# Local layers' softmax: eight exponentials from the score banks in place of three passes

## Chip, cores and metric

The kernel runs on the 8 NeuronCores of one Trainium2 chip, one launch, no exchange between the cores. The metric is device time of the slowest core, in microseconds (us); the smaller the better.

## What is computed

One transformer block over 2048 tokens of width 128, conditioned by a vector that gives scales, shifts and gates. First a global causal attention with 16 heads of 64, then, on the result, a stack of 6 local layers. Each local layer shifts half of the channels by one token, projects to queries, keys and values, normalises queries and keys, turns them (rotary), attends inside a window, projects back, and adds a gated feed-forward part. The part that matters here is the softmax of a local layer:

```python
sim = einsum('bhwie,bhwje->bhwij', bq, bk2) * QK_SCALE
sim = where(mask, -finfo.max, sim)       # a window of 32 keys back
attn = softmax(sim, -1)
out = einsum('bhwij,bhwje->bhwie', attn, bv2)
```

## The kernel before

Each core owns 256 tokens and computes the halo that the six layers need on its own. The program has two parts: the causal attention (until about 600 us) and the local layers, in `windowed_layers`. Within a part every engine runs its own list of instructions in order. The order comes from one list of steps, `STEPS2`, that all engines walk through, each issuing its own share of a step; semaphores hold an engine where it needs another's result. So a late step on one engine holds all that is queued behind it there.

A local layer l has two halves s of the token range, and each half two groups g of 8 heads: a phase p = (l, s, g). The queries of a phase lie in 1 to 3 blocks; most have 2 blocks of 66 to 96 queries, against 32 keys more (98 to 128). There are 50 blocks j. In a block all eight heads go together: 96 x 1024 scores stand in two PSUM banks (`score_banks`), one pair of banks for all blocks. For each block the list has these steps, spread over 5 slots:

- `scores`: TensorE puts the mask into the banks (an identity matmul, L1232) and adds queries times keys (L1237).
- `max`: VectorE takes the negated maximum of each head (L1366), then subtracts it from the scores and writes the result to `probs` in SBUF (L1370).
- `values`: TensorE projects the values (L1216), ScalarE copies them out (L1142).
- `weigh` of two blocks earlier: TensorE applies probabilities to values (L1259), ScalarE copies out (L1153).
- `exp`: ScalarE takes the exponential of `probs` in place (L1136).
- `turn` of the block before, in two halves of four heads: TensorE transposes (L1246), ScalarE copies to `probsT` (L1161). The second half needs the bank that the first copy frees.
- `divide`: VectorE sums the exponentials (L1376) and takes the reciprocal (L1380), GpSimd multiplies (L1100).

Between these steps the list puts pieces of two other streams. The tile stream makes queries and keys of later phases, eight tiles a phase: two projections on TensorE (L1201), the square on ScalarE (L1116), two rotary products on VectorE (L1349, which also wait for the square), their sum on GpSimd (L1092), sums of squares on TensorE (L1208), logarithm and exponential for the norm on ScalarE (L1124, L1129), the scaling on VectorE (L1358). The feed-forward stream follows the last block of a half: output projection (L1271, added at L1389), layer norm, three gate pieces (L1297, L1423), Gelu with a table load before and after (L1179, L1180), product (L1429), and `down` (L1306), which writes the layer's output `xa` (L1436). The tiles of the next layer need that output.

`probs` has 3 buffers (`PROB_BUFFERS`), `negmax`, `den` and `rden` have 2, two PSUM pairs hold tiles. The eight heads' sums lie in `den`, one column a head.

Of the kernel before, what the change touches and what calls it, by code (L numbers as in the profile page):

```python
# [13 lines left out]
ALU = mybir.AluOpType  # L14
ACT = mybir.ActivationFunctionType
AX = mybir.AxisListType
# [738 lines left out]
HEADS_AT_ONCE = HEADS // 2  # L755
# [9 lines left out]
PROB_BUFFERS = 3  # L765
# [161 lines left out]
def windowed_layers(nc, io, keep):  # L927

    with ExitStack() as ctx:
# [3 lines left out]
        def sem(name):  # L933
            return ctx.enter_context(nc.semaphore(name))
# [4 lines left out]
        score_banks = ps[:, 4:6, :]  # L939
# [25 lines left out]
        probs = sb("probs", [BQ, PROB_BUFFERS, HEADS_AT_ONCE, BK])  # L965
        probsT = sb("probsT", [BK, 2, HEADS_AT_ONCE, BQ])
        negmax, den, rden = (sb(n, [BQ, 2, HEADS_AT_ONCE]) for n in ("negmax", "den", "rden_l"))
# [9 lines left out]
        pair_free, side_free = ([sem(f"{n}{u}") for u in range(2)] for n in ("pair_free", "side_free"))  # L977
        squared, added = sem("squared"), sem("added")
        rnorm_ready, rescaled = sem("rnorm_ready"), sem("rescaled")
        scores_full, lowered, probs_ready = sem("scores_full_l"), sem("lowered"), sem("probs_ready")  # L980
        max_done, den_ready = sem("max_done"), sem("den_ready")
        rden_ready, divided = sem("rden_ready_l"), sem("divided")
        turned_full, probsT_ready = sem("turned_full"), sem("probsT_ready")
        weighed, aoT_ready, xb_ready = sem("weighed"), sem("aoT_ready"), sem("xb_ready")
# [118 lines left out]
        @block.scalar  # L1103
        def _(act):
            act.nop().then_inc(rnorm_ready, 1)
            act.nop().then_inc(aoT_ready, 1)
            act.nop().then_inc(probsT_ready, 1)

            act.wait_ge(setup, 1)
            nc.scalar.preload_act_table_set(EXP_LN)  # L1110
            for n, (kind, *args) in STEPS2:
                if kind == "project":
                    p, i = args
                    cols = tile_cols(p, i)[1]
                    act.wait_ge(pair_full, n["pair"] + 1)
                    nc.scalar.activation(square[:, tile_no(p, i) % TILE_BUFFERS, 0:cols], left(n["pair"]), ACT.Square).then_inc(squared, 1)  # L1116
                elif kind == "squares":

                    p, i = args
                    use, t = n["side"], tile_no(p, i)  # L1120
                    cols = tile_cols(p, i)[1]
                    act.wait_ge(side_full, use + 1)
                    act.wait_ge(rnorm_ready, t + 1)
                    nc.scalar.activation(logs[:, 0:cols], side(use)[:, 0:cols], ACT.Ln, scale=2.0 ** NORM_SHIFT, bias=lncols[:, 1:2])\  # L1124
                        .then_inc(side_free[use % 2], 1)
                    act.wait_ge(side_free[use % 2], use // 2 + 1)
                    if t >= TILE_BUFFERS:
                        act.wait_ge(rescaled, t - TILE_BUFFERS + 1)
                    nc.scalar.activation(rnorm[:, tile_no(p, i) % TILE_BUFFERS, 0:cols], logs[:, 0:cols], ACT.Exp, scale=-0.5, bias=lncols[:, 2:3])\  # L1129
                        .then_inc(rnorm_ready, 1)  # L1130
                elif kind == "exp":
                    j, = args
                    _, queries, keys = block_cols(j)
                    act.wait_ge(lowered, j + 1)
                    buf = probs[0:queries, j % PROB_BUFFERS, :, 0:keys]
                    nc.scalar.activation(buf, buf, ACT.Exp).then_inc(probs_ready, 1)  # L1136
                elif kind == "values":
                    j, = args
                    keys = block_cols(j)[2]
                    act.wait_ge(side_full, n["side"] + 1)  # L1140
                    act.wait_ge(weighed, j + 1)
                    nc.scalar.activation(vb[0:keys, j % PROB_BUFFERS, :], side(n["side"])[0:keys, :], ACT.Copy)\  # L1142
                        .then_inc(side_free[n["side"] % 2], 1)
                elif kind == "weigh":
                    j, = args
                    p = ITEMS2[j][0]
                    g = PHASES[p][2]
                    q0, queries, _ = block_cols(j)
                    act.wait_ge(weighed, j + 1 + 3)
                    if p >= 2 and ITEMS2[j][1] == 0:  # L1150

                        act.wait_ge(xb_ready, p - 1)
                    nc.scalar.activation(aoT[:, g, :, q0:q0 + queries],  # L1153
                                         sum_bank[:, 0:4 * queries].rearrange("p (c q) -> p c q", c=4), ACT.Copy).then_inc(aoT_ready, 1)
                elif kind == "turn":
                    j, f = args
                    _, queries, keys = block_cols(j)
                    act.wait_ge(turned_full, 2 * j + f + 1)

                    act.wait_ge(weighed, j + 2)  # L1160
                    nc.scalar.activation(probsT[0:keys, j % 2, 4 * f:4 * f + 4, 0:queries],  # L1161
                                         turned_bank[0:keys, 0:4 * queries].rearrange("p (h q) -> p h q", h=4),
                                         ACT.Copy).then_inc(probsT_ready, 1)
                elif kind == "mean":
                    ln, w = n["ln"], places(*args)[1]
                    act.wait_ge(center_ready, ln + 1)
                    act.wait_ge(xn_ready, ln + 1)
                    nc.scalar.activation(csquare[:, 0:w], center[:, 0:w], ACT.Square).then_inc(csquare_ready, 1)
                elif kind == "variance":
                    use, w = n["side"], places(*args)[1]  # L1170
                    act.wait_ge(side_full, use + 1)
                    nc.scalar.activation(rstd[:, 0:w], side(use)[:, 0:w], ACT.Ln, bias=lncols[:, 0:1]).then_inc(side_free[use % 2], 1)
                    act.wait_ge(side_free[use % 2], use // 2 + 1)
                    nc.scalar.activation(rstd[:, 0:w], rstd[:, 0:w], ACT.Exp, scale=-0.5).then_inc(rstd_ready, 1)
                elif kind == "gelu":
                    w = places(*args)[1]
                    for use in range(n["pair"] - len(HID_TILES), n["pair"]):
                        act.wait_ge(pair_free[use % 2], use // 2 + 1)
                    nc.scalar.activation(gelu[:, :, 0:w], gelu[:, :, 0:w], ACT.Gelu).then_inc(gelu_ready, 1)  # L1179
                    nc.scalar.preload_act_table_set(EXP_LN)  # L1180

        @block.tensor
        def _(pe):
# [3 lines left out]
            for n, (kind, *args) in STEPS2:  # L1187
                if kind == "project":
                    p, i = args
# [13 lines left out]
                elif kind == "squares":  # L1203
                    p, i = args
# [4 lines left out]
                elif kind == "values":  # L1209
                    j, = args  # L1210
                    l, s, g = PHASES[ITEMS2[j][0]]
                    q0, _, keys = block_cols(j)
# [6 lines left out]
                elif kind == "scores":  # L1219
                    j, = args  # L1220
                    p, k = ITEMS2[j]
                    q0, queries, keys = block_cols(j)
# [3 lines left out]

                        pe.wait_ge(rescaled, tile_no(p, TILES))
                    if j:
                        pe.wait_ge(lowered, j)
                    banks = score_banks.rearrange("p r (h k) -> p r h k", h=4)  # L1230
                    for r in range(2):
                        nc.tensor.matmul(banks[0:queries, r, :, 0:keys], identb2[0:queries, 0:queries],  # L1232
# [7 lines left out]
                elif kind == "turn":  # L1240
                    j, f = args
                    _, queries, keys = block_cols(j)
# [6 lines left out]
                elif kind == "weigh":  # L1249
                    j, = args  # L1250
                    _, queries, keys = block_cols(j)
# [11 lines left out]
                elif kind == "output":  # L1263
                    p, = args
# [46 lines left out]
        def _(v):  # L1311
# [23 lines left out]
            for n, (kind, *args) in STEPS2:  # L1335
                if kind == "project":
                    p, i = args
# [9 lines left out]
                    for r, src in ((0, left), (1, right)):  # L1347
                        k = 2 * (i % 2) + r
# [4 lines left out]
                elif kind == "rescale":  # L1353
                    p, i = args
# [5 lines left out]
                elif kind == "max":  # L1360

                    j, = args
                    _, queries, keys = block_cols(j)
                    scores = score_banks.rearrange("p a (h k) -> p (a h) k", h=4)[0:queries, :, 0:keys]
                    v.wait_ge(scores_full, j + 1)
                    nc.vector.tensor_reduce(negmax[0:queries, j % 2, :], scores, AX.X, ALU.max, negate=True).then_inc(max_done, 1)  # L1366
                    v.wait_ge(max_done, j + 1)
                    if j >= PROB_BUFFERS:
                        v.wait_ge(turned_full, 2 * (j - PROB_BUFFERS + 1))
                    nc.vector.tensor_tensor(probs[0:queries, j % PROB_BUFFERS, :, 0:keys], scores, negmax[0:queries, j % 2, :].unsqueeze(2)  # L1370
                                            .to_broadcast([queries, HEADS_AT_ONCE, keys]), ALU.add).then_inc(lowered, 1)
                elif kind == "divide":
                    j, = args
                    _, queries, keys = block_cols(j)
                    v.wait_ge(probs_ready, j + 1)
                    nc.vector.tensor_reduce(den[0:queries, j % 2, :], probs[0:queries, j % PROB_BUFFERS, :, 0:keys], AX.X, ALU.add)\  # L1376
                        .then_inc(den_ready, 1)
                    v.wait_ge(den_ready, j + 1)
                    v.wait_ge(divided, j + 1)
                    nc.vector.reciprocal(rden[0:queries, j % 2, :], den[0:queries, j % 2, :]).then_inc(rden_ready, 1)  # L1380
                elif kind == "output":
                    p, = args
# [219 lines left out]
```

## Time and profile before

| | us |
|---|---|
| median of 3 runs | 1261.7 |
| the runs | 1261.06, 1261.70, 1269.52 |
| span of the profiled execution, slowest core | 1259.7 |
| spans of its cores | 1245.7 to 1259.7 |

The profiled execution has no time of its own on record beside its span. A span counts from the first to the last instruction of a core, a run's time what lies around it too. All rows below are of core 0, the slowest of that execution. Busy time is what an engine spends in its instructions; matmuls are pipelined, and a busy TensorE need not be at its peak. PE is TensorE, PEld its weight loads, DVE VectorE, ACT ScalarE, POOL GpSimd.

### The profile page before, as it was taken

The numbers are of one execution on the slowest core, as the hardware profiler recorded it, in microseconds if no ns is written. First come the engines' busy times: TensorE is split into PE (matmuls) and PEld (weight loads), VectorE is DVE, ScalarE is ACT, GpSimd is POOL, SyncE is SP. The second block draws the span as 40 slices with busy tenths as digits, with TensorE's granted clock in tenths as the row PEclk, the third lists the DMA queues.
The fourth block names the chain that finished last, engine by engine and source line by source line (L and its number), as shares of the span: only waits on it lengthen the run. The fifth ranks groups of instructions, "written<-read, shape, count | busy, mean of one in ns | idle before, by whom it ended". The sixth has DMA issues, their size and how long they took to land. (4 is left out here: it accounts for less than half of the span.)

```text
span 1259.7 us, 17590 instructions; the slowest of 8 cores (1245.7 to 1259.7 us)
## 1 busy us (share of the span) xinstructions
PE 1070.3 (85%) x5604; PEld 667.1 (53%) x5604; DVE 816.2 (65%) x1418; ACT 596.0 (47%) x1256; POOL 459.4 (36%) x466
## 2 busy tenths in 40 slices
PE   6679988999899989996788898888888888887775
PEld 3334434444444345442566676676666666675654
DVE  2843674467547664663568687878877877865572
ACT  4412332333333233333566576676566666753552
POOL 1213463355534463454334143332332332422230
PEclk9856897898889788997889899999999989977795
DMA  6093006230633053503200003001201200300000
GB/s 186 1 196 63 1 9 133 55 63 1 126 63 63 1 109 80 149 18 109 67 1 1 1 2 118 2 1 56 63 1 31 89 1 8 112 1 1 1 2 5
DMA packets 28122, 62.52 MB, mean 50 GB/s; under 512 B 6432, under 2 KB 15870, under 8 KB 23294
## 3 DMA queue, kind: packets, MB, share of 16 engines
q1 hardware_dynamic: 28032, 61.40, 19.7%
q8 instruction: 47, 0.77, 0.2%
q14 instruction: 43, 0.35, 0.1%
HBM read 29.79 MB, written 0.13 MB: 24 GB/s over the span
## 5 line engine op out<-in xcount | busy, mean ns | idle before, releaser
L423 ACT ACTIVATE pt<-ps 128x460 f32<-128x460 f32 (+3 forms) x256 | 129.6, 521 | 317.0 <-PE ps L547 251.4
L349 POOL TENSOR_TENSOR keysum<-pt,keysum 128x460 f32<-128x460 f32 (+3 forms) x160 | 182.3, 1140 | 141.9 <-ACT pt L423 129.7
L661 DVE TENSOR_REDUCE mpart<-ps 128x1 f32<-128x1024 f32 (+3 forms) x128 | 143.2, 1122 | 130.5 <-PE ps L521 83.8
L1092 POOL TENSOR_TENSOR rot<-parts 128x192 f32<-128x192 f32 (+6 forms) x192 | 113.3, 593 | 255.9 <-DVE parts L1349 127.6
L1349 DVE SCALAR_TENSOR_TENSOR parts<-ps,qkcols,shared_c 128x224 f32<-128x224 f32 (+12 forms) x384 | 140.4, 411 | 97.6 <-ACT square L1116 85.9
L1100 POOL TENSOR_TENSOR probs<-probs,rden_l 96x1024 f32<-96x1024 f32 (+4 forms) x50 | 86.7, 1735 | 180.4 <-DVE rden_l L1380 180.4
L1201 PE MATMUL ps<-xa,shared_b 128*128 128x224 f32 (+12 forms) x384 | 111.1, 374 | 37.9 <-DVE parts L1349 18.8
L546 PE MATMUL ps<-qx,kx 128*128 128x460 f32 (+3 forms) x256 | 128.3, 501 | 17.1 <-DVE qm L672 15.4
L565 PE MATMUL ps<-pt,vv 128*64 128x460 f32 (+3 forms) x512 | 138.3, 611 | 0.0
L546 PEld LDWEIGHTS ps<-qx,kx 128*128 128x128 f32 x256 | 55.0, 215 | 130.4 <-issue 94.3
L521 PE MATMUL ps<-kx,qx 64*128 64x512 f32 (+3 forms) x256 | 96.7, 464 | 14.8 <-ACT rden L440 7.1
L1208 PE MATMUL ps<-square,pairones 128*128 128x224 f32 (+12 forms) x384 | 104.0, 355 | 2.7 <-DVEq L1392 1.1
L1201 PE MATMUL ps<-xa,shared_a 128*128 128x224 f32 (+12 forms) x384 | 103.5, 354 | 0.0
L547 PE MATMUL ps<-qm,km 66*128 66x460 f32 (+3 forms) x256 | 102.7, 401 | 0.0
L1201 PEld LDWEIGHTS ps<-xa,shared_b 128*128 128x128 f32 x384 | 70.8, 211 | 57.5 <-DVE parts L1349 31.4
L1129 ACT ACTIVATE rnorm<-logs,lncols 128x192 f32<-128x192 f32 (+6 forms) x192 | 87.2, 454 | 9.0 <-DVE qk L1358 2.9
L1116 ACT ACTIVATE square<-ps 128x192 f32<-128x192 f32 (+6 forms) x192 | 61.5, 320 | 51.7 <-PE ps L1201 49.7
L1358 DVE SCALAR_TENSOR_TENSOR qk<-rnorm,rot 128x192 f32<-128x192 f32 (+6 forms) x192 | 82.4, 450 | 4.5 <-ACT rnorm L1129 3.0
L1124 ACT ACTIVATE logs<-ps,lncols 128x192 f32<-128x192 f32 (+6 forms) x192 | 80.2, 417 | 7.5 <-PE ps L1208 4.5
L1208 PEld LDWEIGHTS ps<-square,pairones 128*128 128x128 f32 x384 | 70.0, 204 | 21.0 <-issue 12.7
L1201 PEld LDWEIGHTS ps<-xa,shared_a 128*128 128x128 f32 x384 | 75.5, 211 | 1.8
L521 PEld LDWEIGHTS ps<-kx,qx 64*128 64x128 f32 x256 | 42.9, 208 | 57.0 <-issue 49.3
(148 smaller groups left out, 1771.3 us busy)
## 6 DMA issues: line engine op xcount, KB each, us to landing
kx<-shared_a SPq DMA_DIRECT2D x32, 256.0 KB, 3.4
kx<-shared_b SPq DMA_DIRECT2D x32, 256.0 KB, 3.6
km<-shared_a SPq DMA_DIRECT2D x32, 256.0 KB, 4.0
shared_b<-in_Wqkv SPq DMA_DIRECT2D x6, 1024.0 KB, 6.7
shared_a<-in_turned SPq DMA_DIRECT2D x6, 1024.0 KB, 9.7
qx<-shared_c SPq DMA_DIRECT2D x64, 64.0 KB, 3.4
wv_l<-in_Wqkv SPq DMA_DIRECT2D x6, 512.0 KB, 10.8
wo_l<-in_Wo SPq DMA_DIRECT2D x6, 512.0 KB, 12.6
```

The lines of the kernel that those rows point to most:

```text
L349: nc.gpsimd.tensor_tensor(out, new, old, ALU.mult if first else ALU.add).then_inc(summed[False], 1)
L423: nc.scalar.activation(pt[:, (KB * n + kb) % PT_BUFFERS, q], score_bank(x)[:, q], ACT.Exp, scale=DH ** -0.5).then_inc(pt_ready, 1)
L521: mm = nc.tensor.matmul(slot(n)[:, c0 - k0:c1 - k0], qx[u][0:DH, i * P:(i + 1) * P], kx[u][0:DH, c0:c1], start=True, stop=c1 < keys)
L546: nc.tensor.matmul(bank[:, q0:CH], kx[u][:, keys], qx[u][:, q0:CH], start=True, stop=False)
L547: mm = nc.tensor.matmul(bank[:, q0:CH], km[u][:, keys], qm[u][:, q0:CH], start=False, stop=not own)
L565: nc.tensor.matmul(out_bank(h)[DH * half:DH * half + DH, q], vv[:, b, h % GROUP, :], pt[:, (KB * h + b) % PT_BUFFERS, q], start=b < 2, sto ...
L661: nc.vector.tensor_reduce(mpart[:, h % 2, i, k:k + 1], slot(n)[:, 0:k1 - k0], AX.X, ALU.max)\
L1092: nc.gpsimd.tensor_tensor(rot[:, tile_no(p, i) % TILE_BUFFERS, 0:cols], parts[:, t % TILE_BUFFERS, 0, 0:cols], parts[:, t % TILE_BUFFERS, ...
L1129: nc.scalar.activation(rnorm[:, tile_no(p, i) % TILE_BUFFERS, 0:cols], logs[:, 0:cols], ACT.Exp, scale=-0.5, bias=lncols[:, 2:3])\
L1201: mm = nc.tensor.matmul(out(use), w[:, l % 2, f:f + P], xa[l % 2][:, c0:c0 + cols], start=True, stop=True)
L1208: nc.tensor.matmul(side(n["side"])[:, 0:cols], pairones[:], square[:, tile_no(p, i) % TILE_BUFFERS, 0:cols], start=True, stop=True).then_i ...
L1349: ins = nc.vector.scalar_tensor_tensor(out=parts[:, t % TILE_BUFFERS, r, 0:cols], in0=src(use), scalar=qkcols[:, l % 2, k:k + 1], in1=tabl ...
```

## The change

In a local layer's softmax ScalarE now reads the scores from the banks itself, one activation a head, with the head's negated maximum as bias and with an accumulated output that collects the head's sum into its column of `den`. VectorE's subtraction into `probs` and VectorE's sum are gone, and with them the semaphores `lowered` and `den_ready`. The exponential waits for the maximum; the next scores wait for the exponentials; the waits that keep a `probs` buffer and a `den` column until they are read go to ScalarE.

```diff
                 elif kind == "exp":
                     j, = args
                     _, queries, keys = block_cols(j)
-                    act.wait_ge(lowered, j + 1)
-                    buf = probs[0:queries, j % PROB_BUFFERS, :, 0:keys]
-                    nc.scalar.activation(buf, buf, ACT.Exp).then_inc(probs_ready, 1)
+                    act.wait_ge(max_done, j + 1)
+                    if j >= PROB_BUFFERS:
+                        act.wait_ge(turned_full, 2 * (j - PROB_BUFFERS + 1))
+                    if j >= 2:
+                        act.wait_ge(rden_ready, j - 1)
+                    scores = score_banks.rearrange("p a (h k) -> p (a h) k", h=4)
+                    for h in range(HEADS_AT_ONCE):
+                        ins = nc.scalar.activation(probs[0:queries, j % PROB_BUFFERS, h, 0:keys], scores[0:queries, h, 0:keys], ACT.Exp,
+                                                   bias=negmax[0:queries, j % 2, h:h + 1], accum_out=den[0:queries, j % 2, h:h + 1])
+                    ins.then_inc(probs_ready, 1)
...
                     if j:
-                        pe.wait_ge(lowered, j)
+                        pe.wait_ge(probs_ready, j)
...
                     nc.vector.tensor_reduce(negmax[0:queries, j % 2, :], scores, AX.X, ALU.max, negate=True).then_inc(max_done, 1)
-                    v.wait_ge(max_done, j + 1)
-                    if j >= PROB_BUFFERS:
-                        v.wait_ge(turned_full, 2 * (j - PROB_BUFFERS + 1))
-                    nc.vector.tensor_tensor(probs[0:queries, j % PROB_BUFFERS, :, 0:keys], scores, negmax[0:queries, j % 2, :].unsqueeze(2)
-                                            .to_broadcast([queries, HEADS_AT_ONCE, keys]), ALU.add).then_inc(lowered, 1)
                 elif kind == "divide":
                     j, = args
                     _, queries, keys = block_cols(j)
                     v.wait_ge(probs_ready, j + 1)
-                    nc.vector.tensor_reduce(den[0:queries, j % 2, :], probs[0:queries, j % PROB_BUFFERS, :, 0:keys], AX.X, ALU.add)\
-                        .then_inc(den_ready, 1)
-                    v.wait_ge(den_ready, j + 1)
                     v.wait_ge(divided, j + 1)
```

## Rows read from the trace of the kernel before

**Rows 1.** The head of the profile's page.

```profile
span 1259.7 us, 17590 instructions; the slowest of 8 cores (1245.7 to 1259.7 us)
```

**Rows 2.** Stretches: length, busy time of PE, PEld, DVE, ACT, POOL; PE clock, DMA.

```profile
600.00:1240.00 640.00, 533.42 (x3783) 414.53 (x3781) 465.40 (x974) 388.79 (x891) 199.62 (x242) 0.91 0.09 26
951.00:998.00 47.00, 39.88 (x310) 31.52 (x308) 37.20 (x80) 32.13 (x74) 15.46 (x20) 1.00 0.26 79
```

**Rows 3.** Waits, 600 to 1240: who, for whom; us in total, times, longest.

```profile
ACT probs L1136 <- DVE probs L1370: 33.5, 23, 2.5
...
PE ps L1201 <- DVE parts L1349: 18.8, 19, 1.8
PE ps L1246 <- ACT probsT L1161: 17.5, 20, 3.8
```

**Rows 4.** Groups by line, 600 to 1240: busy us, mean ns | idle before, releasers.

```profile
L1370 DVE TENSOR_TENSOR probs<-ps,negmax 96x1024 f32<-96x1024 f32 (+4 forms) x50 | 56.0, 1120 | 1.7
L1366 DVE TENSOR_REDUCE negmax<-ps 96x8 f32<-96x1024 f32 (+4 forms) x50 | 55.6, 1111 | 10.2 <-PE ps L1237 10.0
L1376 DVE TENSOR_REDUCE den<-probs 96x8 f32<-96x1024 f32 (+4 forms) x50 | 55.5, 1109 | 2.9
L1136 ACT ACTIVATE probs<-probs 96x1024 f32<-96x1024 f32 (+4 forms) x50 | 48.6, 971 | 33.6 <-DVE probs L1370 33.5
```

**Rows 5.** ScalarE's groups, shapes apart, 600 to 1240.

```profile
L1124 ACT ACTIVATE logs<-ps,lncols 128x224 f32<-128x224 f32 x48 | 21.3, 444 | 2.5 <-PE ps L1208 1.6
...
L1124 ACT ACTIVATE logs<-ps,lncols 128x66 f32<-128x66 f32 x8 | 2.5, 316 | 0.5
```

**Rows 6.** ScalarE's groups before 600 us, the shortest activation.

```profile
L368 ACT ACTIVATE ccol<-ccol 128x1 f32<-128x1 f32 x1 | 0.2, 203 | 8.4 <-DMA cols<-in_beta 8.4
```

**Rows 7.** In order of time, blocks A and B: start, us, engine, instruction [idle before].

```profile
954.44 0.87 ACT L1136 ACTIVATE probs<-probs 68x800 f32<-68x800 f32 x1 [1.15 <-DVE probs L1370]
...
962.26 0.87 ACT L1136 ACTIVATE probs<-probs 68x800 f32<-68x800 f32 x1
...
963.04 0.39 ACT L1161 ACTIVATE probsT<-ps 100x272 f32<-100x272 f32 x1
...
964.69 1.28 ACT L1179 ACT_TABLE_LOAD   x1 [0.20 <-DVE hidden L1423]
```

**Rows 8.** In order of time, block C and the first tile after it.

```profile
968.47 0.39 ACT L1153 ACTIVATE aoT_l<-ps 128x272 f32<-128x272 f32 x1
968.86 0.99 DVE L1370 TENSOR_TENSOR probs<-ps,negmax 68x800 f32<-68x800 f32 x1
...
969.77 0.84 DVE L1436 SCALAR_TENSOR_TENSOR xa<-ps,ffcols,xb 64x192 f32<-64x192 f32 x2
969.88 0.87 ACT L1136 ACTIVATE probs<-probs 68x800 f32<-68x800 f32 x1 [1.02 <-DVE probs L1370]
...
971.62 0.33 ACT L1116 ACTIVATE square<-ps 128x192 f32<-128x192 f32 x1 [0.59 <-PE ps L1201]
```

**Rows 9.** In order of time, the sum of block C in the dense stream.

```profile
983.65 0.98 DVE L1376 TENSOR_REDUCE den<-probs 68x8 f32<-68x800 f32 x1
...
985.70 0.59 PE L1201 MATMUL ps<-xa,shared_b 128*128 128x192 f32 x2 [1.75 <-DVE parts L1349]
```

**Rows 10.** In order of time, block D and what is queued behind it.

```profile
992.23 1.04 ACT L1136 ACTIVATE probs<-probs 96x1024 f32<-96x1024 f32 x1
...
994.03 0.34 ACT L1116 ACTIVATE square<-ps 128x224 f32<-128x224 f32 x1
...
994.26 0.39 ACT L1161 ACTIVATE probsT<-ps 100x272 f32<-100x272 f32 x1
...
994.79 0.42 PE L1246 MATMUL ps<-ident,probs 68*100 68x68 f32 x4 [0.31 <-ACT probsT L1161]
```

**Rows 11.** In order of time, the first tile after another layer's output, and a later one.

```profile
824.41 0.83 PE L1201 MATMUL ps<-xa,shared_b 128*128 128x168 f32 x2 [1.78 <-DVE xa L1329]
...
847.36 0.45 PE L1201 MATMUL ps<-xa,shared_b 128*128 128x168 f32 x2
```

More of the change, by code:

```diff
@@ L979, in windowed_layers @@
         rnorm_ready, rescaled = sem("rnorm_ready"), sem("rescaled")
-        scores_full, lowered, probs_ready = sem("scores_full_l"), sem("lowered"), sem("probs_ready")
-        max_done, den_ready = sem("max_done"), sem("den_ready")
+        scores_full, probs_ready = sem("scores_full_l"), sem("probs_ready")
+        max_done = sem("max_done")
         rden_ready, divided = sem("rden_ready_l"), sem("divided")
```

## Prediction

> **What bounds the kernel now.** I read the busy times by stretch first, then the table of waits, then the groups by line, and last the instructions in order of time for one half of one local layer. The profiled span is 1259.7 us [rows 1]; the local layers take its second half, and only there is anything changed. In the 640 us from 600 to 1240 TensorE is busy 533, VectorE 465, ScalarE 389 and GpSimd 200 [rows 2]: no engine is full, TensorE leads, and the three in-order queues hold one another up. In the 47 us of one layer half (951 to 998) it is the same picture: 39.9, 37.2 and 32.1 [rows 2]. Such a half handles four blocks of eight heads, here called A, B, C and D after the order in which their scores come (A's exponential stands at 954.44, B's at 962.26, C's at 969.88, D's at 992.23 [rows 7, 8, 10]). Between C and D, and again after D, lies the dense stream of projection tiles for the next phases, in which a tile needs TensorE, ScalarE and VectorE one after the other and none of them runs far ahead.
>
> TensorE's waits are spread over many causes; the two largest that this change can touch are 18.8 us for the rotary products on VectorE (19 times) and 17.5 us for ScalarE's copies of transposed probabilities (20 times) [rows 3]. And in 23 of the 50 blocks ScalarE stood idle until VectorE's subtraction was done, 33.5 us in all; in the other 27 it came to the exponential straight from other work [rows 3]. That split decides the forecast: where ScalarE was idle, a longer step that can start earlier costs little; where it was not, each added microsecond lands on what is queued behind.
>
> **The change, part by part.** *Removed from VectorE:* per block one subtraction (mean 1.120 us) and one sum (1.109 us) [rows 4], together 2.23 us, over 50 blocks 111 us. That takes VectorE from 465 to some 354 us in the stretch. The maximum (1.111 us) and the small reciprocal stay.
>
> *Put on ScalarE:* in place of one exponential of 0.971 us [rows 4], eight. The nearest row to one of them is the logarithm of the tiles, which also reads the score memory's kind of bank (PSUM) and takes a column as bias: 316 ns for 66 columns, 444 ns for 224 [rows 5], so 0.81 ns a column, 366 ns for 128 keys and 344 ns for 100. Instructions that follow each other at once overlap: the square at 994.03 lasts 0.34 us, and the copy behind it starts at 994.26, 0.11 before its end [rows 10]. So without any price for collecting the sums, eight take 8 x 0.26 + 0.1 = 2.2 us. No row shows a collected sum on ScalarE. Its lower bound is nothing; a gain I exclude, since the sum is added work. For the other end I take the shortest activation there is, one column in 203 ns [rows 6], as a separate step after each exponential with no overlap at all: 8 x (0.366 + 0.203) = 4.55 us. I take the same short step with the usual overlap, 0.10 us a head, since all neighbouring rows on this engine do overlap: 8 x 0.37 + 0.1 = 3.05 us for 128 keys, 2.85 for 100. ScalarE gains about 2 us a block and goes from 389 to some 490 us: the loads of VectorE and ScalarE change places.
>
> The Trainium skill ("ScalarE: Activation LUTs", What ACT_TABLE_LOAD costs) has a rule that speaks against splitting: an activation with a column as bias pays a fixed 280 ns beside 0.833 ns an element, of which a follower hides 93 ns. By it eight heads of 128 keys take 2.45 us, a fifth of a microsecond more than the rows give, and the forecast would be about 4 us later; the trace's 366 ns is 5% under the page's 387, so I stay with the rows.
>
> *The waits that move.* The exponential now waits for the maximum instead of the subtraction. The scores of the next block wait for the end of the exponentials instead of the subtraction; they come a block later in TensorE's queue, behind the transposes, and the score banks are free by then in all four blocks, so this costs nothing. If no other work stood between (as in the last blocks), TensorE would wait some 2 us longer there. The wait for the probability buffer and the one for the reciprocal two blocks back go to ScalarE; both are for things done a block earlier and cost nothing.
>
> Now what stands behind each exponential in ScalarE's queue, block by block.
>
> A: the exponential starts after 1.15 us of idle time that the subtraction ended [rows 7]. It can start that much earlier and ends about 1 us later than now; behind it is a copy of transposed probabilities that TensorE needs for its second four transposes, but TensorE has the mean of the layer norm to do first. I count 0.
>
> B: no idle time before it [rows 7]. It ends 1.7 us later (2.85 - 0.87, less some 0.3 for an earlier start), and so the copy at 963.04 and, after it, the table load at 964.69 [rows 7] with the Gelu come some 1.4 us later. On VectorE the missing subtraction of C (0.99 us at 968.86), which stands ahead of the layer's output at 969.77 [rows 8], gives most of this back to the path. Net 0.1, counted as 0.
>
> C: ScalarE's queue is now delayed from B on and has no idle time left in it: the copy that stood at 968.47 ends at about 970.2 instead of 968.9, eight exponentials run to 973.0, and the first square of the dense stream starts at 973.3 where it stood at 971.62 [rows 8]. TensorE and VectorE both need that square. +1.7 us.
>
> In the dense stream: the sum at 983.65 (0.98 us) stands ahead of rotary products for which TensorE waits 1.75 us at 985.70 [rows 9]. Without it and its semaphore: -1.05 us. The other such sum of the half has no wait of TensorE behind it; I give it -0.15.
>
> D: the exponential at 992.23 (1.04 us) follows other work with no gap [rows 10], so the missing subtraction brings no earlier start. 3.05 - 1.04 = +2.0 us for the square at 994.03 and the copy at 994.26, for which TensorE already waits 0.31 us with its transposes at 994.79 [rows 10]. TensorE has no other work that it may take out of turn.
>
> Sum of a half: 1.7 - 1.05 - 0.15 + 2.0 = +2.5 us. Of four blocks two waited for the subtraction and two did not, as the 23 and 27 of the whole stage; the half stands for it. There are twelve halves; in the last one no tiles are queued behind, and 1.12 + 0.97 + 1.11 = 3.2 us in a chain become 3.05: nothing. Eleven halves x 2.5 = +27.5 us. The profiled execution's span of 1259.7 lies 2.0 us under the median of 1261.7, which is start and end around it; I take those as unchanged. 1261.7 + 27.5 = 1289.2 us. With the bounds of the eight exponentials (2.2 and 4.55 us), C and D each move by -0.85 or +1.5: 0.8 or 5.5 us a half, +9 or +60 us, 1271 to 1322.
>
> **The rivals.** *Faster:* VectorE is what paces the stage, and the exponentials hide in ScalarE's idle time. For it: ScalarE is idle 251 of 640 us [rows 2], 33.5 of them directly because of the subtraction, and TensorE's largest wait is for VectorE [rows 3]. Against it: idle time of ScalarE lies mostly where no exponential is queued, and 27 blocks have none ahead of them. It decides if ScalarE's delay in C and D is taken up before TensorE needs the squares. Then C and D cost nothing, the sums' 1.2 us a half stay, and half of the idle 33.5 us comes back besides: 11 x 1.2 + 17 = 30 us less, 1232 us; part of it, 1245. Chance 0.19.
>
> *No change:* the delay in D is taken up by the dense stream, C's is not. 11 x (1.7 - 1.2) = 5.5 us, 1267 us. Chance 0.23.
>
> *Slower still:* TensorE's longer stands lower its clock. After the 1.78 us wait at 824.41 two matmuls of 168 columns take 0.83 us, the same two at 847.36 take 0.45 [rows 11]; that is the 1.2 GHz level against 2.4 for some 3 us. If ahead of the dense stream every half met this, some four pairs of matmuls at +0.4 us would add 1.6 us, 11 x 1.6 = 18 us, 1307 us. Beside that row stands the Trainium skill's rule that idleness of TensorE lowers its clock and activity restores it ("TensorE: Matmul & The Clock Gate", Part 1: The HAM clock gate). Chance 0.10. *The sums are collected in a way that keeps the exponentials apart* (the upper bound): 1322 us. Chance 0.06.
>
> **How the numbers follow.** The forecast has 0.42. A measurement of this kernel can hardly tell less than 1% (12.6 us) from no change. Slower by more than that are the forecast and the two last rivals: 0.58. Within it: 0.23. Faster: 0.19. The range goes up to the upper bound, 1322, and below the even case to 1248, which leaves out most of the faster rival and little above, near 2 in 10. The forecast's own range is 1271 to 1322.
>
> **What would show it.** In the changed profile: 400 exponentials of 0.34 to 0.37 us, from the first to the last of a block 2.8 to 3.1 us; if a block takes under 2.4 or over 4, the price of the sums was off. ScalarE at 480 to 495 us and VectorE near 354 in the local stretch. TensorE's wait for the copies of transposed probabilities well above 17.5 us, that for the rotary products well under 18.8. The first square of the dense stream over 1.5 us later after the layer's output than now. The forecast is wrong if ScalarE shows idle time straight ahead of most exponentials (then VectorE's maximum still sets the start), or if TensorE's waits for ScalarE don't grow by about 40 us.

## The result, and the profile after

The changed kernel took 1294.1 us in the median of five runs against 1267.9 for five runs of the kernel before in the same session. Runs that a lower clock of some cores lengthened, as one of these five (1345 us, 0.82 to 0.83 on four cores), are left out of all ratios. The ratio is 1.022, with a 95% interval in brackets [1.0177, 1.0262], which on 1261.7 us is +28 us (22 to 33). The forecast was 1289.2, +27.5.

The profile below is the page of core 0, the core that the rows of before are from: span, then busy time and count by engine over the whole span. (The words on the slowest core in its first line belong to the range of all cores; in this execution core 5 was the slowest.)

```profile
span 1287.6 us, 18241 instructions; the slowest of 8 cores (1272.7 to 1293.7 us)
...
PE 1077.3 (84%) x5604; PEld 668.4 (52%) x5604; DVE 690.7 (54%) x1318; ACT 682.4 (53%) x2006; POOL 459.1 (36%) x466
```

Core 0's span grew from 1259.7 [rows 1] to 1287.6, by 27.9. Over the span VectorE fell from 816.2 to 690.7 us and ScalarE rose from 596.0 to 682.4. TensorE, with the same 5604 matmuls, stayed within 7 us. The change moved load as it says, freed more on VectorE than it put on ScalarE, and lost time.

The mean granted clock of core 0 over the whole span is 0.879 against 0.877, but that takes in the causal attention, which is unchanged. I took the local layers alone, from the first score matmul to the end, from the traces of all eight cores, and the median over the cores. The stage grew from 642.1 to 670.0 us. TensorE's idle time in it grew from 115.7 to 134.4. Its busy time, for the same matmuls, grew from 526.8 to 534.7, at a granted clock of 0.894 in place of 0.904 (mean over its busy time; the records show only 1.0, which is 2.4 GHz, and 0.5, which is 1.2). So of the 28 us some 19 are longer waits, and 8 are matmuls at a lower clock.

The same stretch as [rows 2] (length, busy time of PE, PEld, DVE, ACT, POOL, clock, DMA). It holds 48 of the 50 blocks now, since all of it takes longer.

```profile
600.00:1240.00 640.00, 523.02 (x3638) 402.22 (x3638) 333.96 (x857) 461.08 (x1594) 195.58 (x240) 0.91 0.08 28
```

The waits of that stretch, to be read beside [rows 3] (who, for whom; us in total, times, longest):

```profile
DVE parts L1356 <- ACT square L1116: 141.8, 112, 3.6
...
PE ps L1253 <- ACT probsT L1168: 53.9, 29, 4.0
...
PE ps L1208 <- DVE parts L1356: 14.1, 23, 1.9
```

Three things are to be seen. TensorE's wait for the copies of transposed probabilities tripled, 17.5 to 53.9 us, while that for the rotary products fell only from 18.8 to 14.1. Summed over all of its rows for ScalarE, TensorE waited 35.6 us before and 73.4 now; for VectorE 66.3 before and 41.8 now. And VectorE itself now waits 141.8 us for ScalarE's squares, where it waited 85.9: of the 111 us of passes that left it, half became a wait for the engine that was loaded instead. ScalarE's wait ahead of the exponential, 33.5 us, is gone from the list.

The groups of the exponential, shapes apart, which answer to [rows 4] (busy us, mean ns | idle before):

```profile
L1141 ACT ACTIVATE probs<-ps,negmax 96x128 f32<-96x128 f32 x176 | 61.1, 367 | 0.1
L1141 ACT ACTIVATION_READ_ACCUMULATOR probs<-ps,negmax 96x1 f32 x176 | 36.8, 209 | 0.0
L1141 ACT ACTIVATE probs<-ps,negmax 68x100 f32<-68x100 f32 x80 | 25.9, 343 | 0.0
```

The collected sum is an instruction of its own, 209 ns behind each exponential. How it stands in time is seen in block D, the same block as in [rows 10] (start, us, engine, instruction [idle before]):

```profile
1016.62 0.35 ACT L1141 ACTIVATE probs<-ps,negmax 96x128 f32<-96x128 f32 x1
...
1016.87 0.20 ACT L1141 ACTIVATION_READ_ACCUMULATOR probs<-ps,negmax 96x1 f32 x1
...
1016.96 0.36 ACT L1141 ACTIVATE probs<-ps,negmax 96x128 f32<-96x128 f32 x1
...
1019.26 0.22 ACT L1141 ACTIVATION_READ_ACCUMULATOR probs<-ps,negmax 96x1 f32 x1
1019.36 0.47 ACT L1124 ACTIVATE logs<-ps,lncols 128x224 f32<-128x224 f32 x1
...
1020.24 0.34 ACT L1116 ACTIVATE square<-ps 128x224 f32<-128x224 f32 x1
1020.48 0.39 ACT L1168 ACTIVATE probsT<-ps 100x272 f32<-100x272 f32 x1
...
1020.67 0.81 DVE L1356 SCALAR_TENSOR_TENSOR parts<-ps,qkcols,shared_c 128x224 f32<-128x224 f32 x2 [3.21 <-ACT square L1116]
...
1021.01 0.41 PE L1253 MATMUL ps<-ident,probs 68*100 68x68 f32 x4 [2.13 <-ACT probsT L1168]
```

The run of eight lasts from 1016.62 to 1019.48, 2.86 us; the next exponential starts 0.34 us after the one before. It has no idle time ahead of it. Behind it stand the same square and copy as in [rows 10], and TensorE's wait at the transposes is 2.13 us in place of 0.31: +1.82, which is 2.86 less the 1.04 of the single exponential to the hundredth. VectorE stands 3.21 us at the same place for the square.

The other place that the forecast named is the first square of the dense stream, which stood 1.85 us after the start of the layer's output (969.77 and 971.62 in [rows 8]):

```profile
994.11 0.34 ACT L1141 ACTIVATE probs<-ps,negmax 68x100 f32<-68x100 f32 x1
994.16 0.85 DVE L1435 SCALAR_TENSOR_TENSOR xa<-ps,ffcols,xb 64x192 f32<-64x192 f32 x2 [0.44 <-PE ps L1313]
...
996.94 0.60 ACT L1116 ACTIVATE square<-ps 128x192 f32<-128x192 f32 x2
...
997.49 0.74 DVE L1356 SCALAR_TENSOR_TENSOR parts<-ps,qkcols,shared_c 128x192 f32<-128x192 f32 x2 [2.48 <-ACT square L1116]
```

Now it is 2.78 us: 0.93 later, not the 1.5 or more that was forecast. The exponentials start 0.05 us ahead of the layer's output, where the single one started 0.11 behind it, and the 0.59 us for which ScalarE stood idle ahead of that square [rows 8] are used up; so not all of the longer run reaches the square.

To see where the 28 us lie, I took from the traces of all eight cores the time from the first score matmul of one block to that of the next (of the last block: to the end), and of each the median over the cores. After less before, in us:

| stretch | halves | measured | forecast |
|---|---|---|---|
| layer 0 (blocks 0 to 9) | 2 | +6.6 | 5.0 |
| layer 1 (10 to 19) | 2 | +10.7 | 5.0 |
| layers 2 to 4 (20 to 43) | 6 | +6.5 | 15.0 |
| layer 5 (44 to 49) | 2 | +5.5 | 2.5 |
| all | 12 | +29.3 | 27.5 |

Within layers 2 to 4, by kind of block (means of six): D +2.45 (forecast +2.0), A -0.67 (0), B +0.78 (0), C with the dense stream -1.48 (+0.5). Their sum is +1.1 a half where +2.5 was forecast.

### The profile page after: what moved, and what is told of

It reads as the page before. It is cut to its first block and busy times, and to the rows that moved or that the text cites. A ratio compares the mean times of both kernels' runs of the same rounds, so it can differ in the third digit from the quotient of the medians.

```text
span 1293.7 us, 18241 instructions; the slowest of 8 cores (1272.7 to 1293.7 us)
## 1 busy us (share of the span) xinstructions
PE 1084.8 (84%) x5604; PEld 674.2 (52%) x5604; DVE 690.3 (53%) x1318; ACT 683.2 (53%) x2006; POOL 459.1 (35%) x466
## 5 line engine op out<-in xcount | busy, mean ns | idle before, releaser
L1100 POOL TENSOR_TENSOR probs<-probs,rden_l 96x1024 f32<-96x1024 f32 (+4 forms) x50 | 86.8, 1736 | 166.1 <-DVE rden_l L1379 166.1
L1141 ACT ACTIVATE probs<-ps,negmax 96x128 f32<-96x128 f32 (+4 forms) x400 | 134.8, 357 | 0.1
L1208 PE MATMUL ps<-xa,shared_b 128*128 128x224 f32 (+12 forms) x384 | 111.6, 375 | 26.1 <-DVE parts L1356 14.1
L1215 PE MATMUL ps<-square,pairones 128*128 128x224 f32 (+12 forms) x384 | 107.4, 365 | 8.1 <-ACT square L1116 3.5
L1253 PE MATMUL ps<-ident,probs 96*128 96x96 f32 (+4 forms) x400 | 48.9, 247 | 60.0 <-ACT probsT L1168 58.6
L1365 DVE SCALAR_TENSOR_TENSOR qk<-rnorm,rot 128x192 f32<-128x192 f32 (+6 forms) x192 | 78.3, 426 | 16.0 <-ACT rnorm L1129 14.9
L1141 ACT ACTIVATION_READ_ACCUMULATOR probs<-ps,negmax 96x1 f32 (+4 forms) x400 | 83.6, 209 | 0.0
## 6 DMA issues: line engine op xcount, KB each, us to landing
wv_l<-in_Wqkv SPq DMA_DIRECT2D x6, 512.0 KB, 10.7
```

The source lines that it names most:

```text
L1141: ins = nc.scalar.activation(probs[0:queries, j % PROB_BUFFERS, h, 0:keys], scores[0:queries, h, 0:keys], ACT.Exp, bias=negmax[0:queries, ...
L1208: mm = nc.tensor.matmul(out(use), w[:, l % 2, f:f + P], xa[l % 2][:, c0:c0 + cols], start=True, stop=True)
L1215: nc.tensor.matmul(side(n["side"])[:, 0:cols], pairones[:], square[:, tile_no(p, i) % TILE_BUFFERS, 0:cols], start=True, stop=True).then_i ...
```

## The experiments

Two theories stood first. Theory 1, the forecast's: eight exponentials in place of one hold up what is queued behind them on ScalarE, and VectorE's freed time pays little. Theory 2: the split itself costs little, the collected sums are what costs. All ratios are to the kernel before; us are the ratio on 1261.7.

**Each side by itself.** e1 keeps the eight exponentials with bias and gives the sum back to VectorE. Against the change:

```diff
...
-   bias=negmax[0:queries, j % 2, h:h + 1], accum_out=den[0:queries, j % 2, h:h + 1])
+   bias=negmax[0:queries, j % 2, h:h + 1])
...
+   nc.vector.tensor_reduce(den[0:queries, j % 2, :], probs[0:queries, j % PROB_BUFFERS, :, 0:keys], AX.X, ALU.add)\
+       .then_inc(den_ready, 1)
+   v.wait_ge(den_ready, j + 1)
```

> Eight exponentials from the banks with the maximum as bias, but without collected sums: VectorE's sum over a block (1.11 us) is back. Theory 1 (ScalarE's longer unbroken step holds the tile work and the transposes behind it): the step is 2.2 us instead of 2.8, so some 22 exposed steps give back 0.6 us each, 13 us, and VectorE's sum takes the same 13 us again; ratio to the kernel before 1.015 to 1.028, no better than the change. Theory 2 (collecting the sums is what costs): near the kernel before, 1.00 to 1.01.

Measured 1.0021 [1.0001, 1.0042], +3 us. That is Theory 2's number. Without the sums a run takes 2.15 us for 128 keys, by the timeline of this kernel's core 0:

```profile
992.68 2.15 ACT L1141 ACTIVATE probs<-ps,negmax 96x128 f32<-96x128 f32 x8 [0.61 <-DVE negmax L1373]
```

So collecting adds 0.71 us to a run, 0.09 a head. What e1 can't tell is whether the split is cheap, or dear and paid for by the subtraction that left VectorE. The next kernels price each side with the other unchanged.

e2 takes VectorE's two passes away and leaves ScalarE one exponential, straight from the banks. It leaves out the subtraction of the maximum and the sums, which are set to one. Against the change:

```diff
...
-   for h in range(HEADS_AT_ONCE):
...
+   nc.scalar.activation(probs[0:queries, j % PROB_BUFFERS, :, 0:keys], scores[0:queries, :, 0:keys], ACT.Exp, scale=2.0 ** -7)\
+       .then_inc(probs_ready, 1)
...
+   nc.vector.memset(den[:], 1.0)
```

> VectorE's two passes gone as in the change, but ScalarE keeps one exponential a block, read from the banks with a fixed scale; the maximum is still taken but not subtracted, and the sums are ones, so the softmax is left out in part. It shows what VectorE's freed 2.23 us a block are worth alone. Theory 1: some 13 to 20 us, ratio 0.984 to 0.991. Rival (VectorE paces the stage): 30 us or more, 0.976 or less.

Measured 0.9539 [0.9494, 0.9584], -58 us. Theory 1's number missed by far, and the rival's (VectorE paces the stage, 30 us or more) came out. VectorE's freed time is worth 58 us when ScalarE doesn't pay for it. TensorE's wait for the copies fell from 17.5 to 9.7 us in the same stretch.

e3 does the opposite: it leaves VectorE as before and puts the eight exponentials and their sums on ScalarE beside it, with a column of zeros as bias. Against before:

```diff
...
-   nc.scalar.activation(buf, buf, ACT.Exp).then_inc(probs_ready, 1)
+   for h in range(HEADS_AT_ONCE):
+       ins = nc.scalar.activation(buf[:, h, :], buf[:, h, :], ACT.Exp, bias=zero[0:queries, 0:1], accum_out=spare[0:queries, j % 2, h:h + 1])
+   ins.then_inc(probs_ready, 1)
...
```

> The kernel before with all of VectorE's passes, but ScalarE's one exponential replaced by eight in place, with a column of zeros as bias and sums collected into a spare tile that nothing reads: the cost on ScalarE alone. Theory 1: VectorE's gain and ScalarE's cost add up to the change's 28 us, so 40 to 48 us here, ratio 1.030 to 1.040. If the two engines' loads interact (the burst is exposed only because VectorE is no longer in the way), less, 1.02 or under.

Measured 1.063 [1.0588, 1.0672], +80 us, where 40 to 48 were expected. TensorE's wait for the copies is 72.1 us.

e9 leaves out VectorE's sum alone, so that the softmax is not normalised. Against before:

```diff
...
+   nc.vector.memset(den[:], 1.0)
...
-   nc.vector.tensor_reduce(den[0:queries, j % 2, :], probs[0:queries, j % PROB_BUFFERS, :, 0:keys], AX.X, ALU.add)\
-       .then_inc(den_ready, 1)
-   v.wait_ge(den_ready, j + 1)
```

> The kernel before with VectorE's sum of the exponentials left out (the sums are ones, so the softmax is not normalised); everything else as before. With both passes gone and one exponential the gain was 58 us. If the two passes are worth alike, about 29 us here, ratio 0.977. If the subtraction is the dear one, because the exponential and all behind it wait for it, under 15 us, 0.988 or more; then ScalarE's collecting costs about 25 us more than that.

Measured 0.9651 [0.9604, 0.9697], -44 us: more than expected of it. Taking the subtraction away as well (e2) brings only 14 more.

e12 is e3 without the collected sums. Against e3:

```diff
...
-   ACT.Exp, bias=zero[0:queries, 0:1], accum_out=spare[0:queries, j % 2, h:h + 1])
+   ACT.Exp, bias=zero[0:queries, 0:1])
```

> The kernel before with the one exponential split into eight in place, a column of zeros as bias, no sums collected, all passes of VectorE kept: the price of the split alone. If the earlier results add up (eight with sums 80 us, the change's sums against VectorE's 25 us, VectorE's sum 44 us): 11 to 20 us, ratio 1.009 to 1.016. If the split is the dear part and the collecting is cheap: 1.035 or more.

Measured 1.0348 [1.0301, 1.0395], +44 us. So the split is dear, and Theory 2 falls although its number for e1 came out. From e12 to e1 the subtraction leaves VectorE and the exponentials move from `probs` to the banks: -41 us. The move itself makes a run shorter, 2.43 to 2.15 us for 128 keys; here is a run in e12:

```profile
1043.26 2.43 ACT L1138 ACTIVATE probs<-probs,zero 96x128 f32<-96x128 f32 x8
```

If a microsecond of the run is worth no more than one, that is at most 0.28 x 50 = 14 us, so the subtraction beside eight exponentials is worth 27 to 41.

The prices so far: the split +44, at most 14 less from the banks; collecting +36 (e3 less e12), which is 50 blocks x 0.72 us, about what it adds to a run; the first pass that leaves VectorE -44 (e9) or -27 to -41 (e12 to e1); the second -14 (e9 to e2), or -11 (e1 to the change is +25, less the 36 of collecting). Both sides together, -58 and +66 to +80, give +8 to +22, and the change measured +28: most of it is the sum of two large opposite terms. The intervals of e2, e3 and the change, 5 to 6 us to either side each, could hold a good part of the 6 to 20 us that are left; that the two sides cost something by meeting is not shown.

These prices hold more than waits. The table has the local layers as above (us, medians over the cores, from the trace of each kernel; the clock is the granted one while TensorE is busy):

| kernel | stage | TensorE idle | TensorE busy | clock |
|---|---|---|---|---|
| before | 642.1 | 115.7 | 526.8 | 0.904 |
| the change | 670.0 | 134.4 | 534.7 | 0.894 |
| e9, sum left out | 598.3 | 91.2 | 507.1 | 0.940 |
| e2, both passes left out | 584.0 | 82.4 | 501.8 | 0.951 |
| e12, eight without sums | 684.9 | 151.9 | 533.8 | 0.897 |
| e3, eight with sums | 725.5 | 169.7 | 555.8 | 0.862 |
| e1, eight from the banks, VectorE sums | 649.4 | 128.3 | 521.1 | 0.922 |

Busy time times clock is 476 to 480 us in every row, so the matmuls are the same and the differences in busy time are the clock's. Of e9's gain 25 us are shorter waits and 20 are clock, of e2's 33 and 25; of e3's loss 54 are waits and 29 are clock, of e12's 36 and 7. The same is seen on core 0 (600 to 1240 us, e9 and e3, to be read beside [rows 2]): 134 and 146 ns a matmul, 141 before.

```profile
600.00:1240.00 640.00, 503.56 (x3762) 390.77 (x3762) 390.76 (x917) 381.94 (x874) 193.33 (x234) 0.94 0.07 24
```

```profile
600.00:1240.00 640.00, 499.66 (x3413) 380.64 (x3414) 417.25 (x886) 448.85 (x1502) 181.97 (x222) 0.89 0.09 30
```

Why e1 has a higher clock than the kernel before, with more idle time, is not shown; its traced execution is one of its longer ones, 7 us above the kernel before in the stage where all its runs give 3.

Leaving out the sum also shortens two other steps of VectorE, the scaling in the layer norm (L1405) and the product behind the Gelu (L1429). In the kernel before, on all cores, 80 of 96 of each ran beside GpSimd's product (L1100), and took 1354 and 1240 ns in the mean; the other 16 took 352 and 758. In e9, where GpSimd's product starts earlier (8.3 us after the block's first score matmul in place of 9.9, median of layers 2 to 4), they take 497 and 705 ns in the mean of all. TensorE's waits for the product and for the layer norm's output fall from 20.7 to 13.0 us on core 0, so up to 8 of e9's 44 us go with this and not with the sum's own time in VectorE's queue.

That the second pass brings so little goes with VectorE's wait for ScalarE's squares (600 to 1240 us). When the first pass leaves, it doesn't rise: 85.9 to 76.0 (before to e9), 111.0 to 110.3 (e12 to e1). When the second leaves, it does: 76.0 to 91.0 (e9 to e2), 110.3 to 141.8 (e1 to the change). So with the second pass gone VectorE comes to the tiles early and stands. That this is the whole reason is argued, not shown.

**Can the run on ScalarE be made to hurt less?** e4 issues the eight in two runs of four, the second a slot later in ScalarE's order. Against the change:

```diff
...
-   steps.append(("exp", j))
-elif place == 2 and turned < j:
-   turn(0)
+   steps.append(("exp", j, 0))
+elif place == 2:
+   steps.append(("exp", j, 1))
+   if turned < j:
+       turn(0)
...
```

> The change, with the eight exponentials in two runs of four, the second one slot later in the list, so that tile work stands between them in ScalarE's queue; the work is the same. Theory 1 in its narrow form (an unbroken run of 2.8 us is more than TensorE's two tiles ahead can cover): a third to a half of the loss returns, ratio 1.008 to 1.015. If only the sum of ScalarE's work counts: 1.022 as the change.

Measured 1.0114 [1.0076, 1.0152], +14 us, as expected: with the same work, half of the loss returns when tile work stands between the fours. VectorE's wait for squares fell from 141.8 to 113.9; TensorE's for the copies did not (58.7), since the copy still stands behind all eight.

e13 puts the copy ahead of the exponentials and these a slot later. Against the change:

```diff
+   if turned < j:
+       turn(0)
+elif place == 2:
    steps.append(("exp", j))
-elif place == 2 and turned < j:
-   turn(0)
```

> The change with its list reordered: the first half of the block before's transposes and its copy come ahead of the exponentials, the exponentials one slot later; same work. TensorE waits 54 us for these copies in the changed kernel, nearly all behind the exponentials. If it is this place in ScalarE's queue that costs: half of the loss or more returns, ratio 1.005 to 1.012. If the tiles' squares behind the exponentials are what costs, they are still behind them: 1.018 to 1.025.

Measured 1.0149 [1.0108, 1.0189], +19 us, between the two expectations. The copies no longer hold TensorE; in their place TensorE waits 22.9 us for the exponentials to free the score banks (12 times), and VectorE 19.3 us for the sums.

e17 is e1 with the two runs of four of e4, to see whether the two gains add. Against the change:

```diff
...
+   steps.append(("exp", j, 1))
...
-   bias=negmax[0:queries, j % 2, h:h + 1], accum_out=den[0:queries, j % 2, h:h + 1])
+   bias=negmax[0:queries, j % 2, h:h + 1])
...
```

> What helped, together: the subtraction stays gone (eight exponentials with the maximum as bias), the sums stay on VectorE, and the eight go in two runs of four with tile work between them. Without the two runs this was even with the kernel before (1.002); the two runs took 0.011 off the change. If they add: ratio 0.988 to 0.994, faster than both kernels. If a run of 2.2 us without sums was already short enough for the tiles behind it, or the second four now hold the sum and the scores back: 1.00.

Measured 1.0044 [1.0027, 1.006]: they don't add. The break that was worth 14 us beside collected sums is worth nothing without them; which wait takes its place I didn't settle. This was the candidate for beating the kernel before, and it doesn't.

**Give the copies to VectorE, which has the time?** e5 moves the copies of transposed probabilities from ScalarE to VectorE in the changed kernel, e8 in the kernel before, e11 in e1. The lines that change in each:

```diff
...
-   nc.scalar.activation(probsT[0:keys, j % 2, 4 * f:4 * f + 4, 0:queries],
+   nc.vector.tensor_copy(probsT[0:keys, j % 2, 4 * f:4 * f + 4, 0:queries],
...
```

> The change, with the copies of transposed probabilities (100 of 0.45 us) moved from ScalarE to VectorE, so that they no longer stand behind the eight exponentials. If each microsecond on ScalarE costs about 0.8 and each on VectorE about 0.5 (as the two single-sided kernels gave): 36 us less, 24 more, ratio 1.012. If the place behind the burst is what costs (TensorE waits 59 us for these copies): most of the loss returns, 1.000 or less.

> The kernel before with the same copies moved to VectorE, as a control: is it the move itself or the change that makes it pay? By 0.8 and 0.5 a microsecond: 12 us less, 0.990. If VectorE's queue, which before the change carries all three passes, holds the copies back: even or slower, 1.00 to 1.01.

> Eight exponentials without collected sums (VectorE sums), and the copies of transposed probabilities on VectorE. The kernel without the move was even with the kernel before (1.002). By 0.8 and 0.5 a microsecond: 12 us less, 0.992. If the place behind the burst is what costs: 0.98. If VectorE, with sum and copies again at its old load, holds the copies back: 1.00.

e8 measured 1.0148 [1.0096, 1.0199] and e11 1.0228 [1.0174, 1.0281], both slower than was expected of them. e5 has no interval; the two lowest of its four runs took 1300.4 and 1309.9 us, above the change's 1294.1. TensorE's wait for the copies didn't go away, it changed its owner: 34.3 us for VectorE in e8 (17.5 for ScalarE before), 43.4 in e11 (41.7 in e1), 52.9 in e5 (53.9 in the change). In VectorE's queue the instruction just ahead of a copy for which TensorE waits is mostly a tile's scaling: in e8 for 19.8 of the 34.3 us, in e11 for 30.5 of the 43.4. An engine with idle time isn't an engine that answers early.

**Is the sum worth 44 us because it stands where it does?** e14 moves sum, reciprocal and GpSimd's product in the kernel before two slots earlier, right behind the exponential. Against before:

```diff
-   steps.append(("exp", j))
+   steps += [("exp", j), ("divide", j)]
...
-   steps.append(("divide", j))
```

> The kernel before with VectorE's sum and reciprocal (and GpSimd's product) put right behind the exponential in the list, two slots earlier; same work. While ScalarE is at the exponential VectorE runs out of squares and stands idle. If it is the place of the sum that made it worth 44 us, much of that returns without any work removed: ratio 0.975 to 0.985. If the sum's 1.11 us of VectorE count wherever they stand: 0.998 to 1.005.

Measured 1.0235 [1.0198, 1.0271], +30 us, worse than either. Its waits on core 0, 600 to 1240 us:

```profile
DVE den L1375 <- ACT probs L1135: 38.7, 45, 2.4
...
PE ps L1200 <- DVE xa L1328: 21.0, 5, 4.5
...
PE ps L1200 <- DVE xa L1435: 14.6, 5, 3.8
```

VectorE now stands for the exponential in 45 of the 48 blocks of the stretch, and TensorE gets its layer inputs late (21.0 and 14.6 us, 9.3 and 5.9 before). Over the stage TensorE stands 18 us longer, and its matmuls take 14 us more at a clock of 0.876. So this earlier place is worse than the old one, although here no scaling of the layer norm and no product behind the Gelu runs beside GpSimd's product (341 and 705 ns). Other places were not tried; that the sum's length in VectorE's queue is what costs is argued, not shown.

## Why the prediction came out, and which of its steps did not

**The direction and the size.** +27.5 forecast, +28 measured. The mechanism of the waits, a longer step in an in-order queue with tile work behind it, is shown by TensorE's wait for the copies (17.5 to 53.9), by its waits for ScalarE as a whole (+37.8, about 40 forecast) and by e3 and e4. But the sum had waits alone, and TensorE's idle time grew by 19 us, not 27.5; the other 8 are the clock, which the sum put at nothing. That the totals agree to half a microsecond is luck, as the next points show too.

**The run of eight.** 3.05 us for 128 keys and 2.85 for 100 were forecast with a short step for the sum that overlaps; the trace has 2.86 and, from 994.11 to 996.80, 2.69. The sum's step was taken at 0.10 us a head and is 0.09. The upper bound, 4.55, and its rival (1322 us) are out. The Trainium skill ("ScalarE: Activation LUTs", What ACT_TABLE_LOAD costs) gives 280 ns and 0.833 ns an element for an activation with a column as bias, of which 93 ns overlap with a follower; an estimate from that is 2.45 us for eight of 128. The trace agrees where `probs` is the source (388 ns each and 2.43 us a run in e12) and differs where the banks are (372 ns and 2.15 us in e1).

**D: +2.0.** Right: at the least +1.82, the run's added length and no more, and +2.45 in the mean of layers 2 to 4. e12 and e1 show the same, with +1.38 and +1.09 at the least, about what their runs (2.43 and 2.15 us) take more than the single exponential.

**C: +1.7, and the sums -1.2.** Mis-sized. The first square is 0.93 us later, so the mark of over 1.5 was missed. The absence of the two sums was taken as 1.05 us in the dense stream and 0.15 elsewhere; e9 shows 2.25 us in C with its stream in layers 2 to 4, and -44 over the stage, 3.7 a half, clock and VectorE's shorter steps beside GpSimd included. C with its stream came out at -1.48 instead of +0.5.

**A 0, B 0.** A came out at -0.67 and B at +0.78: near nothing together, not each.

**"The half stands for it".** This step failed. It gave each of eleven halves +2.5 and the last 0. Layers 2 to 4, from which the half was read, lost 1.1 a half; layers 0 and 1 lost 4.3, and layer 5 lost 5.5 where 2.5 was forecast. Layers 0 and 1 have five blocks a half, and the delay shows in more of them: nine of their twenty lost 1.4 us or more, where in layers 2 to 4 it was six of twenty-four, the six Ds. Two errors met by luck, too little gain in the dense stream and too little loss elsewhere.

**The price of each side.** The forecast counted ScalarE's cost as C and D, 3.7 x 11 = 41 us, and VectorE's freed time as 1.2 x 11 = 13 beside what it netted within the blocks. Measured by one-sided kernels, clock included, these are 66 to 80 and 58. The first was half to two thirds of its size and the second under a quarter, and their difference came out.

**The rivals.** *Faster*: its reason is real, VectorE paces part of the stage (-58 us in e2, nearly twice the 30 that the rival had), but ScalarE's delay isn't hidden (+80 in e3). *No change* fits e1, not the change. *Slower still*, by the clock: in part. Its 18 us on top did not come, but 8 us did, and in e3, where TensorE stands most, 29. VectorE's load fell by 125 us (111 forecast); the other 14 are the layer norm's scaling and the product behind the Gelu (27.9 us before, 13.4 now on core 0). ScalarE's rose by 86 (101 forecast). TensorE's wait for rotary products fell by a quarter, not "well under 18.8".

**What stays open.** Whether anything of the 6 to 20 us between the two sides taken singly and the change is more than noise; what of the clock's part follows from which wait; why the break into fours gains only beside collected sums; and what of layer 1's larger loss is due to its order of tiles.

## What to carry to other kernels

When a change takes from one engine and gives to another, price each side by a kernel that does only that side: a small net may be two large terms, and their sizes say which half to keep. Then ask what a price is made of: here TensorE's clock, which fell or rose with the kernel, made a third to nearly a half of three of four prices (e2, e3, e9), and a sixth of the fourth (e12). In queues that hold one another up, the first pass taken from the heavier engine may be worth most of its time (44 us for a sum that was busy 55.5 here) and the next a fraction (14 for 56.0), as the engine then waits for another. An activation split by heads is longer, in the queue where tile work stands behind it: what was one 1.04 us step became 2.15, and 2.86 with sums.

## What the runs showed of the hardware beyond that

A collected sum on ScalarE is a second instruction, ACTIVATION_READ_ACCUMULATOR, 209 ns with the banks as the exponential's source (188 ns in e3 with `probs`), and costs 0.09 us of the queue per activation, as it overlaps on both sides. Short exponentials with a column as bias follow one another faster from the banks than from `probs`: 2.15 against 2.43 us for eight of 128 columns, although one alone differs by only 16 ns (372 and 388).
